# Rounding in place in five staging slots, and GpSimd sums ordered by semaphores: one change to a recurrent and gated feed-forward layer

## The diff under test

1. ScalarE writes the int16 of a piece over the float32 of the same staging slot; the two int16 buffers go, and a fifth slot takes their place. A slot of a piece to be rounded is loaded anew after VectorE's clip, no longer after ScalarE's pass.
2. GpSimd's sums of w2 keep their order by semaphores in place of drains.
3. B of the scan has three buffers, loaded two steps ahead; exp(delta A) has two.
4. The rows of scales (sx, hq) no longer go through DRAM: a diagonal matrix is multiplied by a matrix of ones on TensorE, and ScalarE copies it from PSUM. The steps of the last block move by a unit or two.
5. Units of w1 alone (the first 80) use six banks, the others four.
6. Of w2's left half, 12 pieces are rounded in the last block but one (10 before), and 10 in the last block's first seven tiles (12 in nine before).

```diff
-NSTG = 4
+NSTG = 5
-NB = 4
+NB = 6
+NBB = 4
...
-                for _ in range(2 if _t in (12, 14) else 1):
+                for _ in range(2 if _t % 2 else 1):
                     _put(_w, _ql.pop(0))
-        elif _t < 9:
+        elif _t < 7:
...
-    dA = lambda s: at[0:D, (16 * KB, 20 * KB, 12 * KB)[s % 3]:][:, 0:HL]
-    Bn = lambda s: at[0:D, (32 * KB, 4 * KB)[s % 2]:][:, 0:HL]
+    dA = lambda s: at[0:D, (16 * KB, 20 * KB)[s % 2]:][:, 0:HL]
+    Bn = lambda s: at[0:D, (32 * KB, 4 * KB, 12 * KB)[s % 3]:][:, 0:HL]
...
+    bno = lambda i: i % NB if i < U2B else i % NBB
...
             if o in VSUM:
                 sy.wait_ge(s_vs, VSUM[o] + 1)
+            elif o in QORD:
+                sy.wait_ge(s_q2, QORD[o] + 1)
             else:
                 sy.wait_ge(s_pc, PASS_DONE[o])
...
-        g.dma_start(out=dr["sx_scr"][0].rearrange("(t p) -> p t", p=128), in_=sxi[:],
-                    allow_slow_non_contiguous=True).then_inc(s_sxs, 16)
-        g.wait_ge(s_sxs, 16)
-        g.wait_ge(s_zt, 4 * NT)
-        g.dma_start(out=sxe, in_=dr["sx_scr"][0:1, :].to_broadcast([128, L])
-                    ).then_inc(s_sxl, 16)
+        for t in range(NT):
+            g.tensor_single_scalar(sxd[:, t * 128:(t + 1) * 128], ident[:], sxi[:, t:t + 1],
+                                   ALU.mult).then_inc(s_sxs, 1)
...
                 g.tensor_tensor(MT1[:, c], MT3[:, c], MB11[:, c], ALU.subtract, saturate=False
                                 ).then_inc(s_t1, 1)
-                g.drain()
+                g.wait_ge(s_t1, o + 1)
...
                     g.wait_ge(s_q2, QORD[p] + 1)
-                    g.tensor_tensor(f(4), f(1), f(0), ALU.subtract, saturate=False)
-                    g.drain()
+                    g.tensor_tensor(f(4), f(1), f(0), ALU.subtract, saturate=False
+                                    ).then_inc(s_tr, 1)
+                    g.wait_ge(s_tr, 3 * r + 1)
+                    g.tensor_tensor(f(5), f(3), f(4), ALU.subtract, saturate=False
+                                    ).then_inc(s_tr, 1)
                     g.tensor_tensor(f(1), f(3), f(1), ALU.subtract, saturate=False)
-                    g.tensor_tensor(f(5), f(3), f(4), ALU.subtract, saturate=False)
-                    g.drain()
+                    g.wait_ge(s_tr, 3 * r + 2)
                     g.tensor_tensor(f(6), f(2), f(5), ALU.subtract, saturate=False
                                     ).then_inc(s_tr, 1)
-                    g.wait_ge(s_tr, r + 1)
+                    g.wait_ge(s_tr, 3 * r + 3)
                     g.dma_start(out=dr["w2r_scr"][:, :, r * 512:(r + 1) * 512].rearrange(
...
+        def row_turn(j):
+            pe.wait_ge(s_dg, j + 1)
+            for a in range(4):
+                ins = pe.matmul(ps[4 + j][:, a * 128:(a + 1) * 128], onesm[:],
+                                Mc[:, a * 128:(a + 1) * 128], start=True, stop=True)
+            ins.then_inc(s_rt, 1)
...
-            if kind == "a" and hb == NHB - 1 and t in (4, 8, 12):
+            if kind == "a" and hb == NHB - 1 and t in (5, 9, 13):
                 max_turn(t // 4 - 1)
+            if kind == "b" and hb == NHB - 1 and t in (6, 10, 14):
+                row_turn(t // 4 - 1)
...
-            pe.wait_ge(s_hv, hdone(q))
+            pe.wait_ge(s_hv, hdone(q) - NHC // 2)
...
         def scale_piece(p):
-            n = QORD[p]
             sc.wait_ge(s_stg[p % NSTG], 16 * (p // NSTG + 1))
-            if n >= 2:
-                sc.wait_ge(s_q2, n - 1)
-            sc.activation(i16_s(n), stg_s(p), AF.Copy, scale=wscale(PIECES[p][1])
+            sc.activation(stgi(p), stg_s(p), AF.Copy, scale=wscale(PIECES[p][1])
                           ).then_inc(s_pc, 1)
...
+        def row_out(j):
+            sc.wait_ge(s_rt, j + 1)
+            sc.activation(ev[:, j * 512:(j + 1) * 512], ps[4 + j][:], AF.Copy
+                          ).then_inc(s_row, 1)
```

More of the change, by code:

```diff
@@ L258 @@
 T2_AT = [[] for _ in range(NT)]
-for _o in range(KH // 2):
-    T2_AT[5 + _o * 7 // 11 if _o < 8 else _o + 2].append(_o)
+for _t, _o in zip((4, 5, 5, 6, 7, 7, 8, 9, 9, 10, 11), range(KH // 2)):
+    T2_AT[_t].append(_o)
 T4_AT = [[] for _ in range(NT)]
-T4_AT[13] = [0]
-T4_AT[14] = [1]
-T4_AT[15] = [2]
+for _t, _o in zip((12, 13, 13, 14, 15), range(5)):
+    T4_AT[_t].append(_o)
 HQ_AT = [[] for _ in range(NT)]
-for _n, _t in enumerate((10, 11, 11, 12, 13, 13, 14, 14)):
+for _n, _t in enumerate((9, 9, 10, 11, 12, 13, 14, 14)):
     HQ_AT[_t].append(_n)
 HV_AT = [[] for _ in range(NT + 1)]
-for _n, _t in enumerate((11, 12, 12, 13, 14, 14, 15, 15)):
+for _n, _t in enumerate((10, 10, 11, 12, 13, 14, 15, 15)):
     HV_AT[_t].append(_n)
-T_AT = [[0], [1, 2], [3], [4], [5, 6], [], [7], [8], [9], [], [10], [], [], [], [], []]
+T_AT = [[0], [1, 2], [3], [4, 5], [6], [7], [8], [9], [10]] + [[]] * 7
 U_SPL, U_DU, U_BC0 = 20, 26, 34
@@ L315, in build_core_program @@
     din("y_scr", (D, L), kind="Internal")
-    din("sx_scr", (1, L), kind="Internal")
-    din("hq_scr", (1, L), kind="Internal")
     din("bc_scr", (REP, 2 * NST + 1, L), kind="Internal")
@@ L326, in build_core_program @@
     wq = SB("wq", (128, 4 * 8192), F8)
-    stg = SB("stg", (128, (NSTG + 1) * 2048))
+    stg = SB("stg", (128, NSTG * 2048))
     ev = SB("ev", (128, L))
@@ L374, in build_core_program @@
     sh = at[:, 44 * 256:44 * 256 + NG * HB]
-    pro = stg[:, NSTG * 2048:(NSTG + 1) * 2048]
+    pro = sh[:, 512:1024]
     identb = pro[:, 128:192].bitcast(BF16)
@@ L398, in build_core_program @@
     stg_s = lambda p: stg[:, (p % NSTG) * 2048:(p % NSTG + 1) * 2048]
-    i16_s = lambda n: pro[:, (n % 2) * 1024:(n % 2 + 1) * 1024].bitcast(I16)
+    stgi = lambda p: stg_s(p)[:, 0:1024].bitcast(I16)
+    junk = wqf[:, 4096:6144]
     wq_s = lambda b: wq[:, (WIDX[b] % 4) * 8192:(WIDX[b] % 4 + 1) * 8192]
@@ L412, in build_core_program @@
     sxe = at[:, 24 * KB:32 * KB]
+    sxd = at[:, 16 * KB:24 * KB]
     def sxrow(u, g):
@@ L454, in build_core_program @@
     ps = [es.enter_context(nc.psum_tensor(f"ps{i}", [128, 512], F32)) for i in range(8)]
-    bank = lambda i: ps[i % NB]
+    bno = lambda i: i % NB if i < U2B else i % NBB
+    bank = lambda i: ps[bno(i)]
     s_cst = SEM("s_cst")
@@ L496, in build_core_program @@
     s_ex = SEM("s_ex")
-    s_bl = [SEM(f"s_bl{i}") for i in range(2)]
+    s_bl = [SEM(f"s_bl{i}") for i in range(3)]
     s_cl = [SEM(f"s_cl{i}") for i in range(2)]
@@ L513, in build_core_program @@
     s_hc = SEM("s_hc")
-    s_hqs = SEM("s_hqs")
+    s_dg = SEM("s_dg")
     s_row = SEM("s_row")
+    s_rt = SEM("s_rt")
+    s_sxm = SEM("s_sxm")
     s_hl = [SEM(f"s_hl{i}") for i in range(NHS)]
@@ L541, in bank_wait @@
     def bank_wait(eng, i):
-        k = i - NB
+        k = max([j for j in range(max(0, i - 8), min(i, NU)) if bno(j) == bno(i)], default=-1)
         if k < 0:
@@ L586, in load_h @@
             if n == 0:
-                sy.wait_ge(s_pc, PASS_END)
+                sy.wait_ge(s_q2, NQ)
             if n >= NHS:
@@ L651, in _, with load_b @@
         g.wait_ge(s_sxi, 1)
-        g.dma_start(out=dr["sx_scr"][0].rearrange("(t p) -> p t", p=128), in_=sxi[:],
-                    allow_slow_non_contiguous=True).then_inc(s_sxs, 16)
-        g.wait_ge(s_sxs, 16)
-        g.wait_ge(s_zt, 4 * NT)
-        g.dma_start(out=sxe, in_=dr["sx_scr"][0:1, :].to_broadcast([128, L])
-                    ).then_inc(s_sxl, 16)
-        def load_bc(s):
+        for t in range(NT):
+            g.tensor_single_scalar(sxd[:, t * 128:(t + 1) * 128], ident[:], sxi[:, t:t + 1],
+                                   ALU.mult).then_inc(s_sxs, 1)
+        def load_b(s):
             n = s % NST
@@ L662, in load_bc, with load_c @@
                 g.wait_ge(s_bcs, 16 * REP)
-                g.wait_ge(s_du, 1)
             if s == 1:
                 g.wait_ge(s_dst, 32)
+            if s >= 3:
+                g.wait_ge(s_yp, s - 2)
+            g.dma_start(out=Bn(s), in_=dr["bc_scr"][:, n:n + 1, hf(s)]
+                        .to_broadcast([REP, D // REP, HL])).then_inc(s_bl[s % 3], 16)
+        def load_c(s):
+            n = s % NST
             if s >= 2:
-                g.wait_ge(s_yp, s - 1)
                 g.wait_ge(s_ya, s - 1)
-            g.dma_start(out=Bn(s), in_=dr["bc_scr"][:, n:n + 1, hf(s)]
-                        .to_broadcast([REP, D // REP, HL])).then_inc(s_bl[s % 2], 16)
             g.dma_start(out=Cn(s), in_=dr["bc_scr"][:, NST + n:NST + n + 1, hf(s)]
@@ L713, in _ @@
                 g.dma_start(out=dr["d_scr"][1], in_=du[:, HL:L]).then_inc(s_dst, 16)
-                load_bc(0)
+                load_b(0)
+                load_c(0)
+                load_b(1)
             if u in SCAN_AT:
                 s = SCAN_AT[u]
-                g.wait_ge(s_bl[s % 2], 16 * (s // 2 + 1))
+                g.wait_ge(s_bl[s % 3], 16 * (s // 3 + 1))
                 if s == NST:
@@ L726, in _ @@
                     g.dma_start(out=du0, in_=dr["d_scr"][1]).then_inc(s_dl, 16)
+                if s + 2 < 2 * NST:
```

(77 more changed lines are left out.)

## What the kernel has to compute

```python
def act_quant(x):
    scale = 127.0 / jnp.clip(jnp.max(jnp.abs(x), axis=-1, keepdims=True), EPS)
    return jnp.clip(jnp.round(x * scale), -128.0, 127.0) / scale

def weight_quant(w):                       # ternary: one mean for a whole matrix
    scale = 1.0 / jnp.clip(jnp.mean(jnp.abs(w)), EPS)
    return jnp.clip(jnp.round(w * scale), -1.0, 1.0) / scale

def bitlinear(x, w):
    return jnp.einsum('bsd,hd->bsh', act_quant(x), weight_quant(w))

# x: (8, 2048, 2048); w1, w3: (5632, 2048); w2: (2048, 5632)
xn = _layernorm(x)
# the recurrent branch: layer norm, 2048 -> 96, convolution, silu, a selective scan
# over 2048 positions for 96 channels x 16 states, 96 -> 2048, plus xn
s = _L0_attn_ref(xn, ...)
h = silu(bitlinear(xn, w1)) * bitlinear(xn, w3)
g = silu(bitlinear(h, w2))
out = x + s * g
```

## Baseline

| what | value |
|---|---|
| time, median of three runs (lowest to highest) | 2242.96 us (2228.66 to 2261.44) |
| the profiled execution's own time | 2218.67 us |
| its span on the slowest core | 2217.1 us (the eight cores: 2198.3 to 2217.1) |
| TensorE busy, matmuls | 1990.3 us (90%) |
| VectorE / ScalarE / GpSimd busy | 1430.6 / 989.0 / 486.4 us |
| DMA, mean over the span | 546.40 MB, 246 GB/s |
| TensorE busy in 600 to 700 us | 100.00 us, 465 matmuls, DMA share 0.95 |
| TensorE busy in 1200 to 1300 / 1300 to 1400 us | 75.78 / 76.62 us, DMA shares 0.58 / 0.68 |
| TensorE busy in 1500 to 1600 / 1600 to 1700 us | 77.74 / 88.49 us |

### Profiler output for the unedited kernel

One profiled execution on the slowest core, in us unless ns is written; L12 is line 12 of the kernel. 1 busy time (PEld: TensorE's weight loads), 2 busy tenths in 40 slices (PEclk: granted clock), 3 DMA queues, 4 the chain that ended last, 5 costly groups with the idle time before them and its releaser, 6 DMA issues.

```text
span 2217.1 us, 27940 instructions; the slowest of 8 cores (2198.3 to 2217.1 us)
## 1 busy us (share of the span) xinstructions
PE 1990.3 (90%) x9318; PEld 954.4 (43%) x9318; DVE 1430.6 (65%) x1474; ACT 989.0 (45%) x979; POOL 486.4 (22%) x439
## 2 busy tenths in 40 slices
PE   3785999999999999999999696988699999899998
PEld 3774444444444444444444232433244444344443
DVE  6995332335898976666645344668767776577775
ACT  3894775653222246664644233542243433234341
POOL 0000001000333433223304556453001011110111
PEclk8876899999999999999999899999899999899999
DMA  9997999996999989998978665878875656946561
GB/s 304 319 339 210 292 323 317 327 301 192 281 289 289 316 250 308 275 291 248 300 250 265 214 201 181 310 178 163 135 232 186 225 194 197 299 164 226 195 213 58
DMA packets 155898, 546.40 MB, mean 246 GB/s; under 512 B 22636, under 2 KB 67692, under 8 KB 119436
## 3 DMA queue, kind: packets, MB, share of 16 engines
q1 hardware_dynamic: 57212, 371.92, 53.3%
q0 software_dynamic: 29936, 88.79, 14.2%
q10 hardware_dynamic: 68608, 83.91, 11.8%
HBM read 448.96 MB, written 95.57 MB: 246 GB/s over the span
## 4 chain that ended last, share of the span: by engine, by line
PE 45%; DMA 18%; issue 11%; DVE 10%; DVEq 5%; POOL 4%; ACT 3%; POOLq 2%; SPq 1%; ACTq 1%
PE ps L871 26%; PE ps L910 15%; DMA at<-bc_scr 5%; DMA stg<-w1B 3%; DMA a_scr<-at 3%; PE ps L968 2%; DVE stg L1122 2%; DMA stg<-h_scr 2%; DMA at<-a_scr 2%; DVEq L1171 2%; DMA stg<-w2B 2%; POOL at L746 1%; DVE hm L1262 1%; POOLq L748 1%; POOL ev L678 1%
## 5 line engine op out<-in xcount | busy, mean ns | idle before, releaser
L871 PE MATMUL ps<-qx,wq 128*128 128x512 bf16 x5632 | 1247.2, 385 | 70.1 <-DVE at L1238 60.3
L871 PEld LDWEIGHTS ps<-qx,wq 128*128 128x128 fp8e4 x5632 | 555.5, 99 | 761.2 <-issue 120.6
L1400 ACT ACTIVATE stg<-stg,th 128x2048 int16<-128x2048 f32 x132 | 262.6, 1997 | 254.8 <-DVE at L1095 85.5
L910 PE MATMUL ps<-at,qx 128*128 128x512 fp8e4 x1056 | 240.8, 385 | 36.3 <-ACT at L1574 36.3
L1393 ACT ACTIVATE stg<-stg 128x2048 f32<-128x2048 f32 x120 | 228.8, 1912 | 83.2 <-DMA stg<-w1B 35.0
L1504 ACT ACTIVATE at<-at,th 128x512 f32<-128x512 f32 x176 | 126.1, 716 | 310.0 <-DVE at L1238 307.3
L1250 DVE TENSOR_TENSOR at<-ps,at 128x512 f32<-128x512 f32 x176 | 119.1, 687 | 209.8 <-ACT at L1504 138.5
L1122 DVE TENSOR_TENSOR stg<-stg,ev 128x1536 int16<-128x1536 f32 (+1 forms) x120 | 192.1, 1621 | 65.0 <-DMA stg<-h_scr 60.4
L1238 DVE TENSOR_TENSOR at<-ps,at 128x512 f32<-128x512 f32 x128 | 87.9, 688 | 194.2 <-PE ps L871 108.6
L910 PEld LDWEIGHTS ps<-at,qx 128*128 128x128 f16 x1056 | 103.5, 99 | 173.2 <-issue 58.7
L1262 DVE TENSOR_REDUCE hm<-at 128x256 f32<-128x1024 f32 x80 | 154.4, 1930 | 6.6
(11 more groups left out here) (165 smaller groups left out, 1907.5 us busy)
## 6 DMA issues: line engine op xcount, KB each, us to landing
stg<-w2B SPq DMA_DIRECT2D x88, 1024.0 KB, 9.8
stg<-w1B SPq DMA_DIRECT2D x84, 1024.0 KB, 12.7
stg<-w3B SPq DMA_DIRECT2D x84, 1024.0 KB, 12.0
stg<-h_scr SPq DMA_DIRECT2D x60, 768.0 KB, 6.1
h_scr<-at ACTq DMA_DIRECT2D x176, 256.0 KB, 9.7
stg<-h_scr SPq DMA_DIRECT2D x60, 640.0 KB, 6.0
at<-bc_scr POOLq DMA_DIRECT2D x64, 384.0 KB, 10.9
a_scr<-at ACTq DMA_DIRECT2D x72, 256.0 KB, 22.6
```

What stands on the lines that cost most here:

```text
L871: return pe.matmul(bank(u)[:], wq_s((m, hb))[:, j:j + 128], qx[:, o:o + 512], start=(c == 0), stop=(c == NCC - 1))
L910: ins = pe.matmul(ps_t[:], lhs[:, c, :], rhs[:, c * 512:(c + 1) * 512], start=(first and c == 0), stop=(last and c == KH - 1), skip_group_ ...
L1400: sc.activation(i16_s(n), stg_s(p), AF.Copy, scale=wscale(PIECES[p][1])).then_inc(s_pc, 1)
```

## Timing with the edit

Faster: a run takes 5.5% less time than it did.

The changed kernel takes 2114.36 us (median of four runs, 2106.97 to 2117.57) against 2242.96 us. The ratio on record is 0.9452, with a 95% interval of 0.9386 to 0.9519, or 5.5% faster; the two medians by themselves give 0.943. In some executions the cores of one die show a lower granted clock and the time is longer, and the times here leave these out. The profiled execution of before was its fastest (2218.67 us), and that of after is an ordinary one (2114.46 us), so two traces compared show only 104 of the 129 us.

A forecast was written before the change was run, and what follows sets the result against it. From about 250 us on the prediction took TensorE as the bound and its idle time as what could be won: 50 + 20 + 15 = 85 us, so 2243 - 85 = 2158 us, range 2110 to 2200 us.

The forecast's parts named there:

- The drain waits for the store to land: GpSimd's drain (line 745) in w2's right half: stands until 10.1 us after its store's issue, so every piece pays store latency serially.
- TensorE's wait of 60.1 us for VectorE's copy: Rounding of w2's right half: matmuls wait for VectorE's copy out of PSUM; most should go, taken as 50 us.
- The 10 us held back: Rounding of w2's right half: only 50 of 60.1 us taken, as loads and stores come closer, DMA share near 0.95.
- A piece was put at 6 to 7 us: GpSimd, w2's right half: four sums of 1.1 us (half the 2.11 us row) plus a 1.51 us store issue.
- The later turn of the maxima and the rows from TensorE: Start of the final stage: they take some 20 us of TensorE's 15.5 + 14.2 us of waits.
- A third buffer for B of the scan, a fifth slot and a higher clock: Third buffer for B, fifth slot and higher clock of a TensorE that idles less: 15 us together, an estimate.
- The strongest way to the other side: Slots held until the clip, two units after ScalarE's pass, starve rounding and sums of loads: 2230 us; within 2%, chance 0.10.
- the forecast of 85 us: Whole kernel: total gain predicted, 50 + 20 + 15 us, from 2243 to 2158 us.
- all three terms: 50 us from the copy wait, 20 us from turn and rows, 15 us from B's buffer, fifth slot and clock.

## Looking back

### Why the kernel is faster, and what the prediction had right and wrong

The main cause is the drain. GpSimd makes four sums for each of the 22 pieces of w2's right half and stores them to DRAM. The first drain of a piece stood, 118.6 us in all before, and in 21 of the 22 pieces the next sum began 0.17 to 0.18 us after the store of the piece ahead had landed. So pieces went through one store latency after another, the four buffers came free late, VectorE's clips waited 81.8 us for them, and TensorE waited 47.9 us for VectorE in that stretch (60.3 us over the run). With semaphores in place of these drains and nothing else of the change, the kernel went from 2239.68 us to 2174.51 and 2177.54 us, and the stretch in which the right half is rounded lost 64.7 us. With the drains put back into the changed kernel it took 2162.76 us, 48.4 us more. With the drains back but the stores issued by ScalarE it took 2118.73 us, and the drain took 0.2 us in 21 of 22 pieces: what costs is GpSimd's own store under way, not the drain. Open are the first drain of each kernel, which stood 6.6 to 7.4 us with no such store, and 9.9 us by which the stretch stayed longer with ScalarE's stores than without drains.

The second cause is ScalarE's order in the final stage, some 20 us, and the third the new course of the last block, 19.2 us.

Point by point:

- The drain waits for the store to land, and without it most of TensorE's wait of 60.1 us for VectorE's copy goes, taken as 50 us: the mechanism is right, and TensorE's idle time in the rounding stretch fell by 46.9 us. The 10 us held back were for a DMA system near its limit. The DMA share did come to 0.92 and 0.93 in 1200 to 1400 us, but TensorE was busy for 100.00 and 95.55 us of the two windows. What kept the gain below 60 us is that only 47.9 of the 60.1 us lay in this stretch; the rest lay ahead of it. So the size came out well in part by luck.
- A piece was put at 6 to 7 us, since a row of 2.11 us was read as two sums of 1.1 us: that row is one sum, lengthened beside a clip of VectorE. A sum by itself does take 1.1 us, and a piece took 7.9 us.
- The later turn of the maxima and the rows from TensorE, 20 us: 19.2 us in the last block. The split is not what was said. The earlier places of w2's left pieces and of the first hidden chunks carry some 11 us of it: with them and the in-place rounding undone the last block took 94.2 us instead of 82.8 us, and the turns' wait was 16.6 us instead of 6.8 us. Rows and turn were not tried by themselves, so that the other 8 us are theirs is not shown.
- A third buffer for B of the scan, a fifth slot and a higher clock, 15 us together: the clock alone gave about that. The matmuls of the rounding stretch took 14.7 us less, at a mean granted clock of 0.98 instead of 0.94. The buffer and the slot gave nothing where they work. From the first unit to w2's mean, where the scan lies, the three kernels with two buffers for B took 913.0 to 917.7 us and the five with three took 912.0 to 921.7 us, and with four slots and int16 buffers the rounding stretch was no longer (265.9 against 270.1 us). GpSimd's wait for B fell, but GpSimd does not set the pace there. Its waits from 500 to 1110 us after, total first:

```profile
POOL at L669 <- DVE at L1338: 454.0, 28, 166.5
POOL ev L683 <- DVE at L1338: 41.1, 3, 19.1
POOL at L721 <- ACT at L1548: 19.0, 1, 19.0
```

  Before, 303.1 us of these waits were for B's load and 202.3 us for VectorE; now nearly all is a wait for VectorE. The last scan began at 1095.4 us instead of 1099.4 us.
- What the sum left out: ScalarE's order in the final stage, 21.5 us between the traces. TensorE needs the copy of Y behind product 6 to go on, and a cast ahead of it waits for VectorE: in one step of the old order the cast stood 1.62 us, and TensorE then 1.30 us. With the old order put back into the changed kernel the rest of that stage took 585.7 us instead of 566.3 us. All three kernels with the old order lie at 585.7 to 588.3 us, all five with the new at 559.2 to 572.0 us. No part of the prediction looked at this line, though the page before showed TensorE's 36.3 us of waits there.
- What it left out besides: TensorE reaches its first unit at 225.4 us instead of 230.3 us, and the kernels built on the changed one at 222.7 to 228.5 us, those built on the kernel before at 236.1 and 237.9 us. The row of scales for x is made on TensorE in this stretch now; whether that is the reason was not tried.
- The strongest way to the other side, slots held until the clip so that loads starve the work: ScalarE does wait for loads, 35.1 us in 1150 to 1400 us where it was 1.0 us with int16 buffers, but it has the slack, and the stretch is only 4.2 us longer.

So of the forecast of 85 us all three terms came out near their sizes, the third by its clock alone, and a term of some 20 us was missing. The rounding stretch (61.7 us), the last block (19.2 us), the rest of the final stage (21.5 us) and the small change up to w2's mean (1.9 us) make up the 104 us between the traces. 2158 us were forecast and 2114.36 us measured, inside the range of 2110 to 2200 us but only 4.4 us above its lower end. Of the 44 us between them the order in the final stage has about half. The other half is that the kernel before took 24.3 us more in its median than in the execution that was profiled, from which the waits were read; no trace shows where these 24.3 us lie. That the range held is partly luck.

### What to carry to other kernels

A drain on GpSimd behind a store that it issued itself is a wait for that store (21 of 22 pieces, twice): order that engine's own instructions by semaphores, or issue the stores from another engine. Follow a wait of the bottleneck back through the engines to the one that waits for nothing the profile names, here "issue" on GpSimd. A wait that is long on an engine that doesn't set the pace (303.1 us for B) is worth nothing by itself. A bottleneck that idles less can gain twice, here 46.9 us of idle time and 14.7 us of faster matmuls. And an in-order engine's queue should put what the bottleneck needs ahead of what may wait.

### What the runs showed of the hardware

- A GpSimd drain behind a sum takes 0.2 us with none of GpSimd's stores under way (21 of 22), and otherwise stands until the store has landed, with the next sum 0.17 to 0.18 us behind the landing (21 of 22 before, and 21 of 22 with the drains put back). The first one of a kernel stood 6.6 to 7.4 us with no store under way; why is open.
- A clip on VectorE and a sum on GpSimd lengthen each other where they overlap. Timeline after, both engines:

```profile
1207.99 1.10 POOL L744 TENSOR_TENSOR at<-at 128x512 fp8e4<-128x512 fp8e4 x1
...
1210.10 2.12 DVE L1112 TENSOR_SCALAR at<-stg 128x2048 fp8e4<-128x2048 int16 x1
1211.09 2.08 POOL L748 TENSOR_TENSOR at<-at 128x512 fp8e4<-128x512 fp8e4 x1
...
1218.88 1.09 POOL L748 TENSOR_TENSOR at<-at 128x512 fp8e4<-128x512 fp8e4 x1
...
1220.39 1.22 DVE L1112 TENSOR_SCALAR wq<-stg 128x2048 fp8e4<-128x2048 int16 x1
```

  A sum takes 1.1 us with no clip beside it and 2.08 us beside one; a clip takes 1.22 us with no sum beside it and 2.12 us beside sums. The clips of w2 went from a mean of 1453 ns before to 1751 ns after, where sums and clips overlap more. The Trainium skill, SBUF — State Buffer, section "Who interferes with whom", says that VectorE in a two-port mode and GpSimd exclude each other from a shared pair of ports for a whole instruction; the trace agrees, in that each of the two is longer by somewhat less than the other's length (0.98 and 0.90 us). Whether the clip ran in such a mode no run shows.
